# A graph network on one core: linear and last pass rewritten, with the last normalisation's scale and shift stored in the row

### Which function is being tuned?

```python
h = max(layernorm(x), 0); x = x + two_conv_layers(h, edges)     # first, middle pass
h = max(layernorm(x), 0); x = x + filter_layer(h, edges, edge_attr_20, edge_weight)
...
# linear
h = max(layernorm(x), 0)
x = x + segment_sum(edge_weight[:, None] * h[src], dst, N) @ W.T + b
# last; deg counts src (with one loop per node), loops are edges too
h = max(layernorm(x), 0)
norm = rsqrt(deg)[row] * rsqrt(deg)[col]
x = x + segment_sum(norm[:, None] * h[row], col, N)
```

### What does the change do?

The linear and the last pass get functions of their own. `linear_pass` measures, beside the gathered rows, the rows that it has just made, and stores with each of them `rsqrt(deg)` (column 128), `rstd * rsqrt(deg)` (129) and the shift (130). `last_pass` takes scale and shift from these columns, in the node rows and in the gathered rows, and works out no moments; one load of the node rows serves both the norm and the residual. The moments are combined by six small GpSimd operations in place of VectorE's aggregation; the bias enters the linear sum by a product with the identity. Dependent stages stand a round apart, in up to 8 buffers. GpSimd's programs in the filter and in all four sorted passes are written out in full instead of a loop, and a gather reads its indices in place, without the copy.

```diff
@@ filter_edges
             def gather(i, s):
                 take(pool, s_free, 1)
-                pool.tensor_copy(numbers[:, s, :], k.dst_col[:, bass.ds(i * 2, 2)]).then_inc(s_numbers, 1)
-                take(pool, s_numbers, 1)
                 for q in range(2):
                     pool.indirect_dma_start(out=rows[:, s, q, :], out_offset=None, in_=table,
-                                            in_offset=bass.IndirectOffsetOnAxis(ap=numbers[:, s, q:q + 1], axis=0)).then_inc(s_got[s], 16)
+                                            in_offset=bass.IndirectOffsetOnAxis(ap=k.dst_col[:, i * 2 + q:i * 2 + q + 1], axis=0)).then_inc(s_got[s], 16)
...
-            every_round(pool, ((11, scatter), (0, gather), (11, added)))
+            for r in range(pairs + 12):
+                for lag, stage in ((11, scatter), (0, gather), (11, added)):
+                    if live(r - lag):
+                        stage(r - lag, (r - lag) % 4)
@@ sorted_pass (now for the first and middle pass alone)
             def gather(e, s):
                 take(pool, s_stage, 1)
-                pool.tensor_copy(k.numbers[:, s, :], k.src_col[:, bass.ds(e * B, B)]).then_inc(s_numbers, 1)
-                take(pool, s_numbers, 1)
                 for q in range(B):
                     pool.indirect_dma_start(out=k.stage[:, s, q, 0:in_w], out_offset=None, in_=table,
-                                            in_offset=bass.IndirectOffsetOnAxis(ap=k.numbers[:, s, q:q + 1], axis=0)).then_inc(s_got[s], 16)
-            with pool.Fori(0, STEPS // 4) as u:
-                for s in range(4):
-                    gather(4 * u + s, s)
+                                            in_offset=bass.IndirectOffsetOnAxis(ap=k.src_col[:, e * B + q:e * B + q + 1], axis=0)).then_inc(s_got[s], 16)
+            for e in range(STEPS):
+                gather(e, e % 4)
@@ new
...
+class Rounds:
+    def __init__(self, behind):
+        self.behind, self.first = behind, -(-(behind + 8) // 8) * 8
+        self.last = self.first + (STEPS - self.first) // 8 * 8
+        self.total = STEPS + behind + 1
+    def run(self, eng, stages):
+        def one(r, s, stages):
+            for lag, stage, count in stages:
+                i = r - lag
+                if not isinstance(i, int) or 0 <= i < count:
+                    stage(i, (s - lag) % 8)
+        for r in range(self.first):
+            one(r, r % 8, stages)
+        with eng.Fori(self.first // 8, self.last // 8) as u:
+            for s in range(8):
+                one(8 * u + s, s, stages)
+        for r in range(self.last, self.total):
+            one(r, r % 8, stages)
+    def run_straight(self, stages):
+        for r in range(-8, self.total):
+            for lag, stage, count in stages:
+                if 0 <= r - lag < count:
+                    stage(r - lag, (r - lag) % 8)
...
+def linear_pass(k, a, name, table, out):
+    nc = k.nc
+    sb = k.own
+    A, L = 8, 7
+    rounds = Rounds(A + L + 7)
+    NORMS = STEPS + A + L + 2
...
+            def load(i, s):
+                if known(i, 4):
+                    sp.wait_ge(s_y, i - 3)
+                    sp.wait_ge(s_inv, i - 3)
+                move_rows(sp, x, s % 4, table, i, s_x[s % 4], W)
+            def store(i, s):
+                sp.wait_ge(s_aux, i + 1)
+                move_rows(sp, y, s, out, i, s_stored[s], W, store=True)
+            rounds.run(sp, ((NODE + L - 2, load, STEPS), (NODE + L + 7, store, STEPS)))
...
+            def gather(e, s):
+                if known(e, 8):
+                    pool.wait_ge(s_relu, e - 7)
+                for q in range(B):
+                    pool.indirect_dma_start(out=stage[:, s, q, :], out_offset=None, in_=table,
+                                            in_offset=bass.IndirectOffsetOnAxis(ap=k.src_col[:, e * B + q:e * B + q + 1], axis=0)).then_inc(s_got[s], 16)
+            def moments_of(n, s):
+                half = lambda c: stats[:, s % 2, :, c]
+                pool.wait_ge(s_stats, n + 1)
+                if known(n, 8):
+                    pool.wait_ge(s_shift, n - 7)
+                    pool.wait_ge(s_aux, min(max(n - 7 - (A + L + 2), 0), STEPS))
+                p.tensor_tensor(gap[:, s % 2, :], half(1), half(4), ALU.subtract).then_inc(s_link, 1)
+                p.tensor_tensor(inner[:, s % 2, :], half(2), half(5), ALU.add).then_inc(s_link, 1)
+                pool.wait_ge(s_link, 4 * n + 1)
+                p.tensor_scalar(wide[:, s % 2, :], gap[:, s % 2, :], D / 4, None, ALU.mult).then_inc(s_link, 1)
+                p.tensor_tensor(both[:, s, :], half(1), half(4), ALU.add)
+                pool.wait_ge(s_link, 4 * n + 3)
+                p.tensor_tensor(gap[:, s % 2, :], gap[:, s % 2, :], wide[:, s % 2, :], ALU.mult).then_inc(s_link, 1)
+                pool.wait_ge(s_link, 4 * n + 4)
+                if known(n, 2):
+                    pool.wait_ge(s_std, n - 1)
+                p.tensor_tensor(var[:, s % 2, :], gap[:, s % 2, :], inner[:, s % 2, :], ALU.add).then_inc(s_var, 1)
+            def factor(i, s):
+                n = i + A + L + 2
+                pool.wait_ge(s_rstd, n + 1)
+                pool.wait_ge(s_inv, i + 1)
+                p.tensor_tensor(y[:, s, :, AUX + 1], rstd[:, n % 4, B:rows], y[:, s, :, AUX], ALU.mult).then_inc(s_factor, 1)
+            rounds.run_straight(((-3, gather, STEPS), (1, moments_of, NORMS), (NODE + L + 5, factor, STEPS)))
...
+            def measure(n, s):
+                i = n - (A + L + 2)
+                edges, nodes = not isinstance(n, int) or n < STEPS, not isinstance(n, int) or 0 <= i < STEPS
+                if known(n, 2):
+                    dve.wait_ge(s_var, n - 1)
+                if edges:
+                    dve.wait_ge(s_got[s], uses(n, s, 8, B))
+                    for q in range(B):
+                        made = v.bn_stats(stats[:, s % 2, q, :], stage[:, s, q, 0:D])
+                if nodes:
+                    dve.wait_ge(s_y, i + 1)
+                    for j in range(T):
+                        made = v.bn_stats(stats[:, s % 2, B + j, :], y[:, (s - (A + L + 2)) % 8, j, 0:D])
+                made.then_inc(s_stats, 1)
+            def invert(n, s):
+                dve.wait_ge(s_std, n + 1)
+                if known(n, 4):
+                    dve.wait_ge(s_shift, n - 3)
+                    if not isinstance(n, int):
+                        dve.wait_ge(s_factor, n - 3 - (A + L + 2))
+                    elif n - 4 >= A + L + 2:
+                        dve.wait_ge(s_factor, min(n - 3 - (A + L + 2), STEPS))
+                v.reciprocal(rstd[:, s % 4, :], std[:, s % 2, :]).then_inc(s_rstd, 1)
+            def edge_shift(n, s):
+                dve.wait_ge(s_rstd, n + 1)
+                v.scalar_tensor_tensor(eshift[:, s % 2, :], both[:, s, 0:B], -0.5, rstd[:, s % 4, 0:B], ALU.mult, ALU.mult).then_inc(s_shift, 1)
+            def offset(i, s):
+                dve.wait_ge(s_factor, i + 1)
+                v.scalar_tensor_tensor(y[:, s, :, AUX + 2], both[:, (s + A + L + 2) % 8, B:rows], -0.5, y[:, s, :, AUX + 1], ALU.mult, ALU.mult).then_inc(s_aux, 1)
+            def choose(i, s):
+                if known(i, 4):
+                    dve.wait_ge(s_product, i - 3)
+                write_select(v, k, select, i, s % 4).then_inc(s_select, 1)
+            def finish(i, s):
+                dve.wait_ge(s_product, i + 1)
+                dve.wait_ge(s_x[s % 4], uses_last(i, s, 4))
+                if known(i, 8):
+                    dve.wait_ge(s_stored[s], uses(i - 8, s, 8, 1))
+                v.tensor_tensor(y[:, s, :, 0:D], bank(k.ps_c, s), x[:, s % 4, :, 0:D], ALU.add).then_inc(s_y, 1)
+            v.memset(stats[:, :, :, :], 0.0).then_inc(s_preset, 1)
+            dve.wait_ge(s_preset, 1)
+            rounds.run(dve, ((3, invert, NORMS), (NODE + L - 1, choose, STEPS), (NODE + L + 6, offset, STEPS), (3, edge_shift, NORMS), (0, measure, NORMS),
+                             (NODE + L + 1, finish, STEPS)))
...
+            def root(n, s):
+                act.wait_ge(s_var, n + 1)
+                if known(n, 2):
+                    act.wait_ge(s_rstd, n - 1)
+                sc.activation(std[:, s % 2, :], var[:, s % 2, :], ACT.Sqrt, bias=k.eps[:, 0:1], scale=1.0 / D).then_inc(s_std, 1)
+            def relu(e, s):
+                act.wait_ge(s_shift, e + 1)
+                if known(e, 2):
+                    act.wait_ge(s_eturned, e - 1)
+                for q in range(B):
+                    made = sc.activation(plain[:, s % 2, q, :], stage[:, s, q, 0:D], ACT.Relu, bias=eshift[:, s % 2, q:q + 1], scale=rstd[:, s % 4, q:q + 1])
+                made.then_inc(s_relu, 1)
+            def evacuate(e, s):
+                act.wait_ge(s_eturned, e + 1)
+                if known(e, 2):
+                    act.wait_ge(s_eproduct, e - 1)
+                sc.activation(plain_t[:, s % 2, :, :], bank(k.ps_b, s)[:, 0:B, :], ACT.Copy).then_inc(s_plain_t, 1)
+            def into_ring(e, s):
```

(192 more changed lines are left out.)

38 lines of the change are left out of this document (37 added, 1 removed).

### What does the profiler show before the change?

How to read it: one execution, slowest core, us unless ns; L and a number is a source line. 1 busy time by engine, 2 the same in 40 slices (tenths; PEclk the granted TensorE clock), 3 DMA queues, 4 the chain that set the end, 5 groups by cost and what they waited for, 6 DMA issues and landing times. The chain is left out here.

```text
span 6122.0 us, 139306 instructions
## 1 busy us (share of the span) xinstructions
PE 4390.6 (72%) x28296; PEld 3765.5 (62%) x28297; DVE 4463.9 (73%) x18519; ACT 3312.1 (54%) x9610; POOL 3213.3 (52%) x3747
## 2 busy tenths in 40 slices
PE   2777777789999666666666658996666664777776
PEld 1776676779999555555555545664555554555555
DVE  4777777746666666666666658997777776999998
ACT  1777777733333444444444438996444443666664
POOL 2333333256677466666666664445555553444442
PEclk8999999989999765666666659998999998888888
DMA  1566666668888433333333339997555554777776
GB/s 44 159 163 162 162 162 163 166 176 238 239 239 237 98 51 51 51 51 52 50 51 51 51 42 262 299 298 196 152 152 151 151 152 127 197 196 196 196 196 169
DMA packets 1575301, 918.09 MB, mean 150 GB/s; under 512 B 139004, under 2 KB 1518783, under 8 KB 1575207
## 3 DMA queue, kind: packets, MB, share of 16 engines
q1 hardware_dynamic: 1456039, 760.33, 44.6%
q0 software_dynamic: 119168, 156.70, 15.6%
HBM read 578.05 MB, written 338.63 MB: 150 GB/s over the span
## 5 line engine op out<-in xcount | busy, mean ns | idle before, releaser
L1558 PE MATMUL ps_c<-ring,select 128*128 x12544 | 1856.9, 289 | 339.0 <-ACT ring L1464 334.9
L1558 PEld LDWEIGHTS ps_c<-ring,select 128*128 128x128 f32 x12544 | 1690.0, 204 | 495.0 <-issue 495.0
L1321 POOL DMA_INDIRECT stage<-table,numbers x1176 | 1305.6, 1110 | 671.8 <-POOLq L58 482.6
L1480 ACT ACTIVATE h<-node_x,nshift,nrstd 128x128 f32<-128x128 f32 x1568 | 645.7, 482 | 613.6 <-DVE nshift L1397 613.6
L1370 DVE TENSOR_TENSOR select<-lane,place 128x1024 f32<-128x1024 f32 x784 | 941.8, 1202 | 6.5 <-PEq L118 6.5
L1556 PE MATMUL ps_c<-wt,h_t 128*128 128x128 f32 x3136 | 639.5, 286 | 285.6 <-DVE y L1406 187.1
L629 POOL DMA_INDIRECT sums<-summed,sidx x392 | 629.0, 1605 | 258.7 <-POOLq L58 198.1
L1318 POOL COPY numbers<-src_col 128x2 int32 x784 | 168.0, 214 | 1056.4 <-POOLq L58 1055.2
L1556 PEld LDWEIGHTS ps_c<-wt,h_t 128*128 128x128 f32 x3136 | 486.1, 196 | 333.4 <-DVE y L1406 175.2
L1446 ACT ACTIVATE plain<-stage,eshift,erstd 128x128 f32<-128x128 f32 x784 | 341.3, 482 | 507.6 <-PE ps_b L1514 473.1
L745 ACT ACTIVATE h<-rows,shift,rstd 128x128 f32<-128x128 f32 x392 | 171.8, 485 | 760.8 <-DVE shift L662 760.7
(11 more groups left out here) (207 smaller groups left out, 9979.8 us busy)
## 6 DMA issues: line engine op xcount, KB each, us to landing
table<-y SPq DMA_DIRECT2D x390, 264.0 KB, 5.1
node_x<-table SPq DMA_DIRECT2D x390, 264.0 KB, 3.0
table<-y SPq DMA_DIRECT2D x390, 256.0 KB, 2.3
sums<-zeros SPq DMA_DIRECT2D x195, 264.0 KB
agg<-sums SPq DMA_DIRECT2D x195, 264.0 KB, 5.1
res<-table SPq DMA_DIRECT2D x195, 264.0 KB
node_x<-x SPq DMA_DIRECT2D x195, 256.0 KB, 4.3
node_x<-table SPq DMA_DIRECT2D x195, 256.0 KB, 2.9
```

Source lines behind the costliest of these rows:

```text
L1321: pool.indirect_dma_start(out=k.stage[:, s, q, 0:in_w], out_offset=None, in_=table, in_offset=bass.IndirectOffsetOnAxis(ap=k.numbers[:, s, ...
L1480: made = sc.activation(k.h[:, s, j, :], k.x[:, s, j, 0:D], ACT.Relu, bias=k.nshift[:, o, j:j + 1], scale=k.nrstd[:, o, j:j + 1])
L1558: last = t.matmul(where[:, j, :], k.select[:, s, j * B + q, :], k.ring[:, bass.ds(places[j * B + q], D)], start=(kind == "linear" and q == 0),
```

### How long did it take before?

| | before |
|---|---|
| median of 3 runs, us | 6141.11 (6135.34 to 6180.07) |
| profiled execution, own time, us | 6123.73 |
| its span, us | 6122.0 |
| mean granted clock of TensorE | 0.852 |
| busy us: TensorE, VectorE, ScalarE, GpSimd | 4390.6, 4463.9, 3312.1, 3213.3 |

### Did it help?

The edit saved 9.8% of the run time.

| | before | after |
|---|---|---|
| median, us | 6138.21 (8 runs, 6124.5 to 6180.07) | 5538.52 (8 runs, 5536.1 to 5542.69) |
| profiled span, us | 6122.0 | 5536.9 |
| mean granted clock | 0.852 | 0.868 |
| busy us: TensorE, VectorE, ScalarE, GpSimd | 4390.6, 4463.9, 3312.1, 3213.3 | 4383.5, 3981.3, 3222.5, 3285.1 |

The ratio is 0.9021, 95% interval 0.9001 to 0.9041: 600 us faster. The forecast was 5810 us with a range from 5690 to 5970, so the direction was right and less than half of the gain was missed.

A forecast was written before the change was run, and what follows sets the result against it. Bounds predicted: TensorE in the last pass, GpSimd in the filter and probably the linear pass. From 6141 us, less 270 and 125, plus 65, about 5810 us, 8 in 10 between 5690 and 5970.

The forecast's parts named there:

- Last pass: Last pass: VectorE bounds old step of 4.76 us, TensorE new one near 3.3 us; 285 us won, counted as 270.
- slower side: Whole kernel: GpSimd needs 6.5 us per linear step, last pass keeps slow matmuls, scatter landing holds filter: 6540 us; slower 0.04.
- slow matmuls: Last pass: a step's sixteen matmul records that took 3.26 us came after an idle TensorE; a busier one should show fewer.
- the spared transfer: Last pass: one of three row transfers is taken off the queues, with no time of its own given.
- Filter: Pass over edges: GpSimd's loop of 8.1 us loses copy and wait, 0.76 us x 196 = 149 us, counted as 125.
- Linear pass: Linear pass: GpSimd probably bounds the new step, likely 4.8 us against 4.46; 196 x 0.34 us, about 65 us lost.
- The first passes: First two sorted passes: they wait for ScalarE and TensorE, not for gathers, so nothing is won.

### Why was the prediction wrong in size?

**What made the kernel faster.** The main cause is the work that VectorE no longer does in the last pass: that pass fell by 418 us, from 4.76 to 2.65 us a step, and with nearly the same VectorE work put back on tiles of its own the kernel took 5872.2 us in place of 5538.5, 334 us more. Then VectorE was busy 500 of 500 us, as it had set the old step (0.95 busy); without that work TensorE sets the step. The second cause is the copy of the indices, with the wait for it, in GpSimd's loop in the filter: with it put back alone the kernel took 5687.2 us, 149 more. With the gathers changed but the old linear and last pass the kernel took 5935.8 us, so the two new functions together are worth 397 us.

**Last pass: right mechanism, a term mis-sized. This is the step of the prediction that failed most.** The prediction said that VectorE bounds the old pass and that TensorE would bound the new one, near 3.3 us a step, and counted 270 us; it was 418. The step was put together from two spans and two gaps before them, 1.12 + 1.95 + 2 x 0.24. That sum is 3.55 and not the 3.3 us stated (one gap gives 3.31); by 3.55 the gain would have been 237 us, so this slip brought the forecast 49 us nearer to the result by luck. The sum was also wrong in kind: spans on TensorE overlap, so that a step is read from start to start, and the gaps of 0.24 us stand before weight loads, which run beside the matmuls, or were a wait for VectorE. In the trace before, the sums start 0.95 us after the product with the identity, not 1.12; afterwards they start 0.86 us behind it, and the next product 1.79 us behind them, while their span says 1.95. That makes 2.65 us a step. The 0.65 us by which 3.3 is too much, times 196, are 127 us, and 15 more were lost by counting 270 where 196 x (4.76 - 3.3) is 285. The other 5 lie in the fill and end of the pass.

**The clock did not set the old step.** The prediction tied its slower side to "slow matmuls" of TensorE, and expected fewer of them with a busier TensorE. That came true: the granted clock was 1.00 over 5100 to 5400 us, and the new step of 2.65 us, which TensorE sets, is measured at that clock; what a lower one would cost there no run shows. The gain does not come from it. Before, the granted clock of the pass was 0.86 and some groups of sixteen took 3.26 or 3.32 us in place of 1.95; the steps around a slow group were as long as the others: the products with the identity start at 5495.65, 5500.44, 5505.23 and 5510.02, 4.79 us apart each time, with slow and fast groups between them (TensorE's timeline of the kernel before):

```profile
5495.65 1.12 PE L1548 MATMUL ps_c<-h,ident 128*128 128x512 f32 x2 [1.86 <-DVE y L1420]
5496.60 1.95 PE L1558 MATMUL ps_c<-ring,select 128*128 x16
5500.44 1.49 PE L1548 MATMUL ps_c<-h,ident 128*128 128x512 f32 x2 [1.89 <-DVE y L1420]
...
5510.02 1.12 PE L1548 MATMUL ps_c<-h,ident 128*128 128x512 f32 x2 [1.89 <-DVE y L1420]
5510.98 3.32 PE L1558 MATMUL ps_c<-ring,select 128*128 x16
```

TensorE had room for the slow ones, since VectorE set the step. Windows of the kernel before show the clock in the third number from the end:

```profile
5500.00:5502.00 2.00, 1.56 (x4) 0.82 (x5) 1.75 (x14) 0.52 (x4) 0.78 (x2) 0.76 0.72 192
5502.00:5505.00 3.00, 2.98 (x16) 2.79 (x15) 3.00 (x17) 2.57 (x8) 1.33 (x2) 0.59 0.67 185
5505.00:5510.00 5.00, 2.90 (x18) 2.24 (x18) 4.63 (x28) 3.09 (x11) 2.12 (x4) 1.00 0.69 188
```

The fall after 5500 us follows 1.89 us in which TensorE waited for VectorE; but the same wait stands before groups that stayed fast (at 5519.57 us, for one), so it does not alone decide. The Trainium skill, page "TensorE: Matmul & The Clock Gate", Part 1, says that the array runs at either 1.2 or 2.4 GHz and nothing between. The mean of 0.59 over 5502 to 5505 agrees if the lower level, 0.50, held for some four fifths of these 3 us (an estimate from the mean).

**Fewer transfers: hardly anything.** The prediction named the spared transfer among the changes without a price. With the second load of the node rows put back alone the kernel took 5562.0 us, 24 more; the queues then moved 335 GB/s.

**Staging and buffers: little by themselves.** With half of the buffers in the last pass the kernel took 5545.1 us, 7 more. With VectorE's work put back the step was 4.35 us and not the old 4.76: 80 us over the pass are what the new order, the vanished waits and the spared load gave while VectorE set the step. Of the 0.41 us, 0.25 were VectorE waiting for ScalarE's square root (31.6 us in 125 times, before); the other 0.16 are VectorE's own busy time, 4.51 us before and 4.35 now, with one operation fewer. Not shown is whether the old order, with four buffers and dependent stages closer together, could have come down to 2.65 us with the lighter work: no run put the old order back alone. So the new order may still be needed for the whole of the 418 us.

**Filter: right, but rounded down.** The sum said 149 us for the copy and the wait on it, and the prediction counted 125, since a wait for landed scatters might come to the front. With the copy alone put back the loss was 149 us, so no such wait came to the front. The stage fell by 162 us in the traces, 13 more. Some 12 of these go with the written-out program, the only other change in the filter: with the copy back and the program still written out, the filter's gathers start between 2032.0 and 3569.7 us, 1537.7 us in all, where they took 1549.9 in the kernel before and 1388.6 in the changed one. (In five further runs with the same filter they took 1393.3 to 1394.8, so these 12 us are known to some 6.)

**Linear pass: right mechanism, too dear.** The prediction had GpSimd bound the new step at 4.8 us and 65 us lost; the step stayed 4.46 us and the stage grew by 15 us, which must lie in its fill and end. GpSimd is the bound: with three of its seven small operations and two waits left out (the variance then lacks a part), and nothing taken off the others, the kernel took 5414.8 us, 124 fewer. That the new bound gives just the old step is chance. What was too high were the two gathers, taken at 1.19 us each where they take 0.99 on average (the 1.19 was the mean of spans in the old pass, some of which were stretched to 1.46): 0.40 us a step. The waits and gaps, some 0.4 us above 4.4, were about right: with gathers of 0.99 the same sum is 3.98, and the step is 0.48 longer. VectorE was put at 4.1 us by adding spans and was busy 3.20. The small operations start 0.16 to 0.27 us apart, but for the first, whose successor starts 0.58 us behind it.

**The first passes: nothing forecast, 21 us measured** in the traces, in the stages before the filter. The prediction said that they wait for ScalarE and TensorE and not for gathers. With the old linear and last pass the filter also began at 2030 us, so this belongs to the gathers' part. Some 18 of the 21 lie in the middle pass, whose selects span 777 us before and 759 after; from 1250 to 1350 us, where it fills, TensorE has 712 matmul records in place of 620, and from 1350 to 1900 us 4932 in place of 4863. That the gathers, without the copy between them, fill the first buffers sooner fits this; no run tests it.

The four differences, 148 + 37 + 50 + 21 us, are 256 of the 271.5 us between forecast and measurement. The rest is of the size of the 17 us by which the profiled execution of the kernel before (6123.7 us) was shorter than the 6141 us from which the prediction started.

### What carries over to other kernels?

Read the cost of a stage on a pipelined engine from start to start, in a stretch where it runs back to back if the trace has one, and not by adding spans and issue gaps. Before pricing a slow clock or a transfer, look whether the step got longer where it occurred: here slow matmuls stood in steps of 4.79 us like all others. Work done over and over on a gathered row (moments of 128 values) can be done once by the pass that writes the row, and three values stored beside it; it then costs where it is made: here it made GpSimd the bound of one pass, whose step stayed the same, and the next pass, freed of that work, took 2.1 us less a step.

### What did the runs show of the hardware?

- In the filter, GpSimd's wait on its own copy before a gather cost more than the copy. The copy of 128x2 values is 0.18 us elsewhere in the same kernel, but copy and wait (with the decrement of the semaphore) together put 0.76 us into each round: the gather began 0.86 us after the copy's end with the wait, 0.30 us after the previous operation without it. The Trainium skill, page "GPSIMD Engine Reference", in the note that consecutive Pool instructions are not a barrier, says that completion holds back whoever waits for the semaphore and not the next instruction; the 0.86 against 0.30 us agree with that.
- In the linear pass such waits, there without the decrement and before a small operation, cost little, though the result had only just been made: two operations start 0.14 us and a third 0.08 us after the end of the result that they wait for, and the seven small operations take 1.76 us from the first one's start to the last one's end. Whether the decrement or the gather behind it makes the wait in the filter dear was not tested.
- The DMA queues moved 335 GB/s in the last pass with the second load, of rows of 512 and 528 bytes with the gathers among them, and the step was only 0.1 us longer than without that load.
- The granted clock of the last pass was 0.86 before the change, where TensorE waited 1.84 to 1.91 us in 59 of 99 steps from 5300 us on and 0.20 to 0.68 us in the others, behind slow matmuls; it was 1.00 with VectorE's work put back, where TensorE waited about 1.44 us in every step. The shorter waits are what the traces show beside the higher clock; that they are the cause was not tested, and the old linear pass, with waits of 1.65 to 1.75 us for the sums, ran at 1.00.
